# One value tile per step in the unblocked attention of an eight-layer kernel

**Trace summary.** The page is one execution under the profiler, slowest core; times in us unless marked ns, Lnnn a source line. Parts: engine busy times, 40 slices in busy tenths (PEclk is TensorE's granted clock), DMA queues, the critical chain, the costliest instruction groups (busy, mean ns, idle before and its releaser), DMA issues.

```text
span 2526.2 us, 63931 instructions
## 1 busy us (share of the span) xinstructions
PE 2047.0 (81%) x20012; PEld 1151.2 (46%) x20012; DVE 1839.3 (73%) x3701; ACT 1284.7 (51%) x2711; POOL 569.2 (23%) x1161
## 2 busy tenths in 40 slices
PE   4459885788888688649999996659999999999745
PEld 3336552567777553324444444413333333333534
DVE  4866767755556458748888886669999999999471
ACT  4321115633333230236777774538888888888511
POOL 4322233134444310201111111001111111111303
PEclk9755557999999979869999998869999999999876
DMA  2342210000000000031111110131111111111001
GB/s 57 83 123 70 70 45 18 8 0 0 0 0 0 1 9 0 12 112 33 32 32 32 37 26 4 46 86 39 38 38 38 38 38 38 39 39 33 22 0 33
DMA packets 140882, 86.62 MB, mean 34 GB/s; under 512 B 67338, under 2 KB 120211, under 8 KB 140756
## 3 DMA queue, kind: packets, MB, share of 16 engines
q1 hardware_dynamic: 140756, 84.95, 13.6%
HBM read 57.01 MB, written 27.26 MB: 33 GB/s over the span
## 4 chain that ended last, share of the span: by engine, by line
PE 50%; DVE 16%; ACT 5%; issue 5%; DMA 1%; SPq 1%; POOL 1%; DVEq 0%; POOLq 0%; ACTq 0%; PEldq 0%
PE psum L2282 13%; PE psum L2260 11%; PE psum L2271 8%; DVE ba_blockmax L2525 5%; DVE X L1424 2%; PE psum L2291 2%; ACT tt_sg L1786 1%; DVE tt_aT L1841 1%; PE psum L1745 1%; PE psum L1754 1%; PE psum L1352 1%; PE psum L1735 1%; SPq L2187 1%; DVE row_stats L148 1%; PE psum L1764 1%
## 5 line engine op out<-in xcount | busy, mean ns | idle before, releaser
L2525 DVE TENSOR_REDUCE ba_blockmax<-psum 128x16 f32<-128x1024 f32 x512 | 602.4, 1218 | 35.5 <-PE psum L2260 32.8
L2364 ACT ACTIVATE ba_pt<-psum 128x512 f32<-128x512 f32 x1024 | 550.6, 598 | 71.1 <-PE psum L2271 52.9
L2260 PE MATMUL psum<-ba_ks,ba_qs 64*128 64x512 bf16 x1024 | 341.9, 414 | 40.2 <-DMA ba_ks<-ba_kstk 20.1
L2527 DVE TENSOR_REDUCE sa_negmax<-psum 128x1 f32<-128x1024 f32 x256 | 304.3, 1221 | 85.2 <-PE psum L2260 77.4
L2364 ACT ACTIVATE sa_pt<-psum 128x512 f32<-128x512 f32 x512 | 269.8, 599 | 115.8 <-PE psum L2271 113.0
L2282 PE MATMUL psum<-ba_pt,ba_vh 128*32 128x256 f32 x4096 | 314.3, 390 | 0.1
L2271 PE MATMUL psum<-ba_qs,ba_ks 64*128 64x512 bf16 x1024 | 313.6, 381 | 0.8 <-ACT ba_pt L2364 0.8
L2260 PE MATMUL psum<-sa_ks,sa_qs 96*128 96x512 bf16 x512 | 206.7, 409 | 27.7 <-DMA sa_ks<-sa_kstk 24.2
L2260 PEld LDWEIGHTS psum<-ba_ks,ba_qs 64*128 64x128 bf16 x1024 | 113.1, 149 | 231.8 <-issue 229.1
L2271 PE MATMUL psum<-sa_qs,sa_ks 128*128 128x512 bf16 x512 | 193.8, 382 | 1.5 <-ACT sa_pt L2364 1.5
L2282 PEld LDWEIGHTS psum<-ba_pt,ba_vh 128*32 128x32 f32 x4096 | 92.3, 108 | 154.5 <-issue 146.6
(11 more groups left out here) (454 smaller groups left out, 3883.7 us busy)
## 6 DMA issues: line engine op xcount, KB each, us to landing
ba_qs<-ba_qstk SPq DMA_DIRECT2D x128, 48.0 KB
ba_ks<-ba_kstk SPq DMA_DIRECT2D x128, 48.0 KB
dn_pst<-dn_arena SPq DMA_DIRECT2D x32, 128.0 KB, 2.5
dn_tst<-dn_arena SPq DMA_DIRECT2D x8, 512.0 KB, 5.8
dn_arena<-dn_tst SPq DMA_DIRECT2D x8, 512.0 KB, 4.2
dn_arena<-dn_pst SPq DMA_DIRECT2D x8, 512.0 KB, 6.4
ba_qs<-ba_qstk SPq DMA_DIRECT2D x128, 32.0 KB
ba_ks<-ba_kstk SPq DMA_DIRECT2D x128, 32.0 KB
```

The costliest lines, as they stand in the source:

```text
L2260: last = nc.tensor.matmul(bank(2 * slot + h), qs[b][0:KP, :].rearrange("p (a r) -> p r a", r=NTB)[:, r, :], ks[b][0:KP, h * HALF:(h + 1) * ...
L2364: nc.scalar.activation(pt[x_][:, :, h * P:(h + 1) * P].rearrange("p j (a m) -> p j a m", m=2), bank(4 + slot).rearrange("p (a j m) -> p j ...
L2525: ins = nc.vector.tensor_reduce(blockmax[g][:, r, :], src.rearrange("p (n s) -> p n s", s=BLOCK), AXX, ALU.max, negate=True)
L2527: ins = nc.vector.tensor_reduce(negmax[g][:, r:r + 1], src, AXX, ALU.max, negate=True)
```

**Timings so far.**

| What | us |
|---|---|
| median of three runs | 2526.87 |
| the profiled execution, its own time | 2527.97 |
| the span of that execution | 2526.2 |
| TensorE (PE) busy in the whole span | 2047.0 (81%) |
| VectorE (DVE) busy in the whole span | 1839.3 (73%) |
| ScalarE (ACT) busy in the whole span | 1284.7 (51%) |
| from 1220.90 to 1385.23, within `sa` (164.33 us): PE / DVE / ACT busy | 164.33 / 132.50 / 121.42 |
| from 1740 to 2260, within `ba` (520.00 us): PE / DVE / ACT busy | 506.81 / 492.27 / 450.92 |
| line 2282 in `sa`: PE busy, 2048 records | 136.8 |
| line 2282 in `ba`: PE busy, 4096 records | 314.3 |

**Reference program.**

```python
def _L2_attn_ref(x, Wq, bq, Wk, bk, Wv, bv, gamma, beta):
    H = 8
    ...
    q = (xn @ Wq + bq).reshape(B, S, H, dk).transpose(0, 2, 1, 3)
    k = (xn @ Wk + bk).reshape(B, S, H, dk).transpose(0, 2, 1, 3)
    v = (xn @ Wv + bv).reshape(B, S, H, D).transpose(0, 2, 1, 3)
    scores = jnp.einsum('bhsd,bhtd->bhst', q, k) / jnp.sqrt(jnp.asarray(dk, x.dtype))
    p = jax.nn.softmax(scores, axis=-1)
    att = jnp.einsum('bhst,bhtd->bhsd', p, v)
    out = att.reshape(S, B, D, H).sum(axis=-1).reshape(B, S, D)
    return out
```

**Patch.** The schedule of the blocked attention is used by both. For the unblocked one the value products of tiles 0 and 1 stay together in step 3, and the others move: tile 2 from step 5 to 4, tile 4 from step 7 to 6, tile 6 from step 9 to 8, while tiles 3, 5 and 7 stay in steps 5, 7 and 9 without their partner. The blocked attention is built as before.

```diff
-    value_tiles = {3: (0, 1), 4: (2,), 5: (3,), 6: (4,), 7: (5,), 8: (6,), 9: (7,)} if blocked else {3: (0, 1), 5: (2, 3), 7: (4, 5), 9: (6, 7)}
+    value_tiles = {3: (0, 1), 4: (2,), 5: (3,), 6: (4,), 7: (5,), 8: (6,), 9: (7,)}
```

**After the run.** Run time went up by 0.92%.

The kernel became slower: 2551.6 us median (2547.7 to 2552.68) beside 2527.54 us for the kernel before, a ratio of 1.0092 with a 95% interval from 1.0075 to 1.011. By the ratio this is +23 us, between 19 and 28.

A forecast was written before the change was run, and what follows sets the result against it. The prediction took TensorE to set the pace in the unblocked attention: 27 us for 96 broken pairs less 5 us of stall gave +22 us. Leaning slightly above that, it expected 2550 us, range 2542 to 2558.

The forecast's parts named there:

- TensorE sets the pace there: Unblocked attention: TensorE busy for all of 164.33 us, VectorE 132.50, ScalarE 121.42, so the distance between TensorE's matmul starts counts.
- A broken pair costs 0.28 us: TensorE's path, unblocked attention: 0.14 + 0.06 + 0.08 us per broken pair; three in each of 32 heads make 27 us.
- Evener steps give back a stall of 0.16 us per head: Once per head, eight scores run ahead of VectorE; smoother steps should remove that stall, 32 x 0.16 = 5 us back.
- The transpose behind a value tile may cost a little more: Step 4 of the unblocked attention: the transpose now stands right behind a value tile; no size given, leaning slightly above the sum.
- The strongest way to the other side: Weight loads hide TensorE's switches, singles cost like pairs, 0.16 us per head returns: about 2522 us; chance of faster 0.05.

**Why the prediction was right.**

The main cause: the change breaks three pairs of value tiles per head, and each break makes TensorE switch once more from the scores to the value products and back, for 0.29 us. TensorE is the engine that sets the pace in this attention, so the 96 switches show in full, about 28 us, less 5 us from a stall that went. Measured were +23 us (19 to 28), 2551.6 against 2527.54 us, and 22.0 us in the trace from the first value product to the last. The forecast was 2550, with a range from 2542 to 2558.

- *TensorE sets the pace there, so only the distance between its starts counts.* This held. From the first to the last value product of this attention the time grew from 381.4 to 403.4 us, and VectorE's wait for TensorE from 77.4 to 101.8 us.
- *A broken pair costs 0.28 us, read from starts in the trace of the kernel before.* It cost 0.29: two steps with one tile each take 3.19 us, two steps with a pair 2.90. With a single pair broken in each head the kernel took 4.0 us more (1.5 to 6.6), one switch less the stall below. With two pairs broken inside their own step it took 11 us more (7 to 14), although no product had moved to another step. So it is the number of switches that costs, and not where the products stand.
- *Evener steps give back a stall of 0.16 us per head, 5 us in all.* The amount held: in the kernel before a row score waits for VectorE's maximum once per head; in the kernel after that wait is gone, and VectorE waits for TensorE 213 times in this attention, where it did 93 times. The reason given, evener steps, is wider than needed. With only one pair broken the stall went as well, though eight scores still ran in a row there: TensorE came later by the switch ahead of them, and VectorE waited for it.
- *The transpose behind a value tile may cost a little more.* It cost 0.04 us per head, 1 us in all; the forecast stood about as much above its sum of +22 us.
- *The strongest way to the other side: the switches are hidden behind weight loads, 2522 us.* The half of it that gives back the stall came true, the half that hides the switches did not. Among the scores of the trace the weights load ahead of their matmul, by 0.24 us in one of them; at a switch the load starts with the matmul, after 0.40 to 0.43 us without any load.

What in a switch costs the time was left open by the forecast. One small matmul that nothing reads was added behind the scores of steps 0, 4 and 6 of each head. Such a place cost 0.30 us for a weight tile of 128 by 32 in float32 and 0.26 in bfloat16, but 0.14 and 0.06 for one of 128 by 128. For the added matmul the narrow shape alone thus makes 0.16 to 0.20 us. With the narrow shape it starts 0.31 us behind the score ahead of it, as a value tile does, and with the wide one 0.21 to 0.22. How the 0.29 us of a broken pair divides is not settled. About half of it, 0.14, is by how much the two gaps around a value tile exceed the 0.22 between scores; the other half is that two single tiles hold TensorE for 1.15 us and a pair for 1.00, and no run takes that apart.

The Trainium skill, "TensorEngine Tiling (Array Packing)", section "Key Properties", says that changing the tiling mode, and not just the tile, drains TensorE. The traces fit that: with the added float32 matmul the weights of the 128 by 32 tile began to load 0.31 us after the score before it had started, together with their own matmul, and those of the 128 by 128 tile at that score's start, 0.21 us ahead of theirs. That TensorE is empty in between is not shown by them.

**What to carry to other kernels.**

Where TensorE sets the pace, as here, the order of the same matmuls can have a price: count the changes of weight shape per round and read what one costs from the distance between starts, not from the durations, which overlap. That one stage has a schedule is no reason to give it to its twin: look at which engine sets the pace in each. No run here tried pairs in the blocked attention. Spreading the work paid back only a stall here, 0.16 us per head, against 0.29 for each of the three pairs that it broke up.

**What the runs showed of the hardware that I had not expected.**

A float32 matmul of 4 columns with a weight tile of 128 by 128, among bfloat16 scores with as many weight columns, cost 0.14 us, while the same matmul with a quarter of the weight columns cost 0.30. And turning the narrow one from float32 into bfloat16, one record in place of two, saved only 0.04, where it saved 0.08 for the wide one. The three wide bfloat16 matmuls of a head made it only 0.11 us longer, as one of them fell where a score had been waiting for VectorE anyway.
